# A graph attention layer: four stretches of the sorted edges side by side in each group, joined afterwards

### What is the reference?

```python
q = (x @ Wq).reshape(n, H, DQK)                 # H = 8 heads of 16
wk = mlp2(edge_features, k_w1, k_b1, k_w2, k_b2)
wv = mlp2(edge_features, v_w1, v_b1, v_w2, v_b2)
k = tensor_product(x_dst, edge_sh, wk, Cqk).reshape(-1, H, DQK)
v = tensor_product(x_dst, edge_sh, wv, Cv).reshape(-1, H, DV)
attn = jnp.einsum('ehd,ehd->eh', q[edge_src], k)
amax = jax.ops.segment_max(attn, edge_src, num_segments=n)
ex = jnp.exp(attn - amax[edge_src])
denom = jax.ops.segment_sum(ex, edge_src, num_segments=n)
alpha = ex / (denom[edge_src] + 1e-16)
upd = jax.ops.segment_sum(v * alpha[..., None], edge_src, num_segments=n)
```

### What was edited?

The sorted edges are cut into four stretches of 202 tiles, and group g takes tile g of each. The logits of the four tiles are written to four quadrants of 32 partitions, 128 columns wide, and are scanned there, so each scan carries a stretch of its own. The exponentials are made on 128 columns straight from the transposed logits in PSUM, together with a scale factor per stretch, and multiply the transposed values in PSUM. GpSimd scales one column per stretch, at a window shifted by the stretch's number. After the loop join_streams brings the nodes that two stretches share to one maximum, and copies the four parts into acc_out. The diff, cut to its core:

```diff
+SPAN = G
+PIECES = 4
+PIECE = NP // PIECES
+ACCW = NP + PIECE
...
+            def exponentials(g, p):
+
+                act.wait_ge(et_ps, g + 1)
+                if not (is_first(g, 0) or is_first(g, 1)):
+                    act.wait_ge(added, STEPS * (g - 1))
+                nc.scalar.activation(et[p][:], b_attn[:, 0:P + TG], ACT.Exp).then_inc(et_sb, 1)
...
-                    act.wait_ge(ex_sb, g)
-                    for t in range(TG):
-                        mine = slice(t * COLG, (t + 1) * COLG)
-                        nc.scalar.copy(ex_packed[mine, :], ex[q][mine, t * P:(t + 1) * P]).then_inc(packed, 1)
-                    act.wait_ge(vt_ps, g)
-                    nc.scalar.copy(vt[:], b_hid_vt[:].rearrange("p (t c) -> p t c", t=TG)).then_inc(vt_sb, 1)
-                    act.wait_ge(et_ps, g)
-                    nc.scalar.copy(et[:], b_wv_den[:, 0:TG * COLG].rearrange("p (t c) -> p t c", t=TG)).then_inc(et_sb, 1)
...
+                pool.wait_ge(et_sb, g + 1)
                 pool.wait_ge(sum_sb, COPIES * (g + 1))
                 pool.wait_ge(low_ready, (KC - 1) * (min(g + 4, G) if isinstance(g, int) else g + 4))
+                pool.sem_inc(pool_go, 1)
                 if not is_first(g, 0):
                     pool.wait_ge(added, STEPS * g)
-                pool.sem_inc(pool_go, 1)
-                first_col = sb["acc_den"][:, :, bass.ds(bases[0], 1)]
-                pool.tensor_tensor(first_col, first_col, factor, ALU.mult).then_inc(added, 1)
+                    pool.sem_inc(pool_go, 1)
                 for t in range(TG):
-                    pool.wait_ge(added, STEPS * g + t + 1)
-                    if t == TG - 1:
-                        pool.wait_ge(topped, min(g + 3, G) if isinstance(g, int) else g + 3)
+                    first_col = sb["acc_den"][:, :, t:][:, :, bass.ds(bases[t], 1)]
+                    factor = et[p][:, P + t:P + t + 1].unsqueeze(1).to_broadcast([P, 2, 1])
+                    pool.tensor_tensor(first_col, first_col, factor, ALU.mult).then_inc(added, 1)
+                for t in range(TG):
+                    pool.wait_ge(added, STEPS * g + TG + t)
                     pool.sem_inc(pool_go, 1)
-                    window = sb["acc_den"][:, :, bass.ds(bases[t], P)]
+                    window = sb["acc_den"][:, :, t:][:, :, bass.ds(bases[t], P)]
                     pool.tensor_tensor(window, window, sums[p][:, :, t, :], ALU.add).then_inc(added, 1)
...
-                sp.dma_start(mask[p][:, 0:GE], dram["dst_step"][bass.ds(g * GE, GE)].partition_broadcast(P)
-                             ).then_inc(mask_in[p], 16)
+                for t in range(TG):
+                    sp.dma_start(mask[p][t * COLG:(t + 1) * COLG, 0:P],
+                                 dram["dst_step"][bass.ds(g * GE + t * P, P)].partition_broadcast(COLG)
+                                 ).then_inc(mask_in[p], 16)
...
                     last_part(g, p).then_inc(k_ps, 1)
+                if has_two(g):
+                    prepare(*in_two(g, n, p))
+                if front:
                     split_product(b_v, "L2_Cv", g, p, False).then_inc(v_ps, 1)
-                if back:
-                    pe.wait_ge(vx_ready, g)
-                    if next:
-                        pe.wait_ge(hid_sb, 2 * (g + 2) - 1)
-                    for t in range(TG):
-                        mm = nc.tensor.transpose(b_hid_vt[:, t * P:(t + 1) * P], vx[:, t * P:(t + 1) * P], sb["ident"][:])
-                    mm.then_inc(vt_ps, 1)
-                if front:
                     pe.wait_ge(u_ready, g + 1)
                     if next:
                         pe.wait_ge(hid_sb, 2 * (g + 2))
-                    nc.tensor.matmul(b_attn[:], sb["head_sum"][:], u[:], start=True, stop=True).then_inc(attn_ps, 1)
+                    else:
+                        pe.wait_ge(et_sb, g)
+                    for t in range(TG):
+                        mm = nc.tensor.matmul(b_attn[t * COLG:(t + 1) * COLG, 0:P], sb["head_sum"][:, 0:COLG],
+                                              u[:, t * P:(t + 1) * P], start=True, stop=True)
+                    mm.then_inc(attn_ps, 1)
+                    pe.wait_ge(vw_ready, g + 1)
+                    if not next:
+                        pe.wait_ge(vx_ready, g)
+                    for t in range(TG):
+                        mm = nc.tensor.transpose(b_hid_vt[:, t * P:(t + 1) * P], vw[p][:, t * P:(t + 1) * P],
+                                                 sb["ident"][:])
+                    mm.then_inc(vt_ps, 1)
+                if next:
+                    pick_q(*after(g, n, p))
+                if front:
+                    pe.wait_ge(shifted, g + 1)
+                    nc.tensor.transpose(b_attn[:, 0:P], below[:], sb["ident"][:])
+                    pe.wait_ge(spread_out, g + 1)
+                    nc.tensor.matmul(b_attn[:, P:P + TG], sb["alike"][:], spread[:], start=True, stop=True
+                                     ).then_inc(et_ps, 1)
                 if back:
                     if front:
                         pe.wait_ge(w_sb, 2 * (g + 1))
                     else:
                         pe.wait_ge(sum_sb, COPIES * (g - 1))
-                    pe.wait_ge(packed, TG * g)
-                    nc.tensor.transpose(b_wv_den[:, 0:P], ex_packed[:], sb["ident"][:]).then_inc(et_ps, 1)
-                if next:
-                    pick_q(*after(g, n, p))
-                if has_two(g):
-                    prepare(*in_two(g, n, p))
-                if back:
-                    pe.wait_ge(vt_sb, g)
+                    pe.wait_ge(vx_ready, g)
                     pe.wait_ge(onehot_ready, g)
                     for t in range(TG):
-                        nc.tensor.matmul(b_wk_sum[:, t * P:(t + 1) * P], vt[:, t, :], onehot[q][:, t, :],
+                        nc.tensor.matmul(b_wk_sum[:, t * P:(t + 1) * P], vx[q][:, t, :], onehot[q][:, t, :],
                                          start=True, stop=True)
-                    pe.wait_ge(et_sb, g)
                     for t in range(TG):
-                        mm = nc.tensor.matmul(b_wv_den[t * COLG:(t + 1) * COLG, t * P:(t + 1) * P], et[:, t, :],
-                                              onehot[q][:, t, :], start=True, stop=True)
+                        mm = nc.tensor.matmul(b_wv_den[t * COLG:(t + 1) * COLG, t * P:(t + 1) * P],
+                                              et[q][:, t * COLG:(t + 1) * COLG], onehot[q][:, t, :], start=True, stop=True)
                     mm.then_inc(sum_ps, 1)
...
             def weigh(g, p):
 
-                dve.wait_ge(ex_sb, g + 1)
-                dve.wait_ge(vw_ready, g + 1)
-                if not is_first(g, 0):
-                    dve.wait_ge(vt_ps, g)
-                dve.tensor_tensor(vx[:], ex[p][:, 0:GE], vw[p][:], ALU.mult).then_inc(vx_ready, 1)
+                dve.wait_ge(et_sb, g + 1)
+                dve.wait_ge(vt_ps, g + 1)
+                if not (is_first(g, 0) or is_first(g, 1)):
+                    dve.wait_ge(sum_ps, g - 1)
+                per_head = et[p][:, 0:P].rearrange("p (t j) -> p t j", t=TG)[:, :, 0:H]
+                dve.tensor_tensor(vx[p][:].rearrange("p t (d h) -> p t d h", h=H),
+                                  b_hid_vt[:].rearrange("p (t d h) -> p t d h", t=TG, h=H),
+                                  per_head.unsqueeze(2).to_broadcast([P, TG, DH, H]), ALU.mult).then_inc(vx_ready, 1)
 
             def maxima(g, n, p):
 
                 q = 1 - p
                 dve.wait_ge(attn_ps, g + 1)
-                dve.wait_ge(mask_in[p], 16 * (n + 1))
-                dve.tensor_tensor_scan(run[p][:], mask[p][:, 0:GE], b_attn[:], run[q][:, GE - 1:GE],
+                dve.wait_ge(mask_in[p], 16 * TG * (n + 1))
+                dve.tensor_tensor_scan(run[p][:], mask[p][:, 0:P], b_attn[:, 0:P], run[q][:, P - 1:P],
                                        ALU.add, ALU.max).then_inc(ran, 1)
                 dve.wait_ge(ran, g + 1)
-                dve.tensor_tensor_scan(backward(top, GE), backward(mask[p], GE + 1), backward(run[p], GE), LOWEST,
+                dve.tensor_tensor_scan(backward(top, P), backward(mask[p], P + 1), backward(run[p], P), LOWEST,
                                        ALU.add, ALU.max).then_inc(topped, 1)
                 dve.wait_ge(topped, g + 1)
-                if not (is_first(g, 0) or is_first(g, 1)):
-                    dve.wait_ge(added, STEPS * (g - 2) + 1)
-                dve.tensor_tensor(ex[p][:, 0:GE], b_attn[:], top[:], ALU.subtract).then_inc(shifted, 1)
-
-                dve.scalar_tensor_tensor(out=ex[p][:, GE:GE + 1], in0=run[q][:, GE - 1:GE], scalar=top[:, 0:1],
-                                         in1=zero[:], op0=ALU.subtract, op1=ALU.min).then_inc(shifted, 1)
+                dve.tensor_tensor(below[:], b_attn[:, 0:P], top[:], ALU.subtract).then_inc(shifted, 1)
+                dve.scalar_tensor_tensor(out=fall[:], in0=run[q][:, P - 1:P], scalar=top[:, 0:1],
```

(214 more changed lines are left out.)

37 lines of the change are left out of this document (12 added, 25 removed).

### What did one profiled run look like?

One profiled execution on the slowest core, in us unless ns is written; L12 is line 12 of the kernel. 1 busy time (PEld: TensorE's weight loads), 2 busy tenths in 40 slices (PEclk: granted clock), 3 DMA queues, 4 the chain that ended last, 5 costly groups with the idle time before them and its releaser, 6 DMA issues. The chain is left out here.

```text
span 4749.0 us, 93479 instructions
## 1 busy us (share of the span) xinstructions
PE 4159.9 (88%) x21268; PEld 2933.5 (62%) x21268; DVE 3671.3 (77%) x7892; ACT 2762.9 (58%) x7136; POOL 2268.4 (48%) x2659
## 2 busy tenths in 40 slices
PE   4999879699999999999999999999987777777776
PEld 2444444566666666666666666666665666666665
DVE  8999755499999999999999999999973555555554
ACT  3888600288888888888888888888861100000000
POOL 2000000255555555555555555555531777777774
PEclk9999879699999999999999999999995555555555
DMA  2222145488877888778877878877751333333332
GB/s 87 108 85 105 81 187 215 109 174 171 174 171 171 172 170 173 171 172 172 172 171 170 173 174 173 173 170 172 171 113 31 78 76 76 77 76 76 78 76 47
DMA packets 576478, 639.81 MB, mean 135 GB/s; under 512 B 204472, under 2 KB 416248, under 8 KB 572482
## 3 DMA queue, kind: packets, MB, share of 16 engines
q1 hardware_dynamic: 517362, 554.10, 48.9%
q0 software_dynamic: 52288, 81.11, 8.7%
q10 hardware_dynamic: 6736, 3.53, 0.3%
HBM read 584.50 MB, written 53.94 MB: 134 GB/s over the span
## 5 line engine op out<-in xcount | busy, mean ns | idle before, releaser
L1337 POOL DMA_INDIRECT attn_rows<-x_twice,attn_idx x808 | 865.2, 1071 | 284.6 <-issue 261.8
L1717 POOL DMA_INDIRECT msg_rows<-a_rows,msg_idx x808 | 780.2, 966 | 366.8 <-issue 217.7
L1359 POOL TENSOR_TENSOR acc_den<-acc_den,attn_sums 128x256 f32 x808 | 552.3, 684 | 581.3 <-DVE attn_top L1603 442.9
L1756 PE MATMUL msg_at_dst<-msg_bwin,msg_pick 128*128 128x64 f32 x1616 | 397.6, 428 | 269.7 <-DVE msg_pick L1782 249.5
L1695 ACT ACTIVATE msg_msg<-msg_pre 128x256 f32<-128x256 f32 x202 | 84.1, 417 | 942.5 <-DVE msg_pre L1796 942.5
L1756 PEld LDWEIGHTS msg_at_dst<-msg_bwin,msg_pick 128*128 128x128 f32 x1616 | 359.8, 328 | 350.1 <-DVE msg_pick L1782 325.6
L1565 DVE TENSOR_TENSOR attn_z<-attn_xt,attn_sh 128x512 f32<-128x512 f32 x808 | 539.5, 688 | 36.2 <-ACT attn_xt L1252 12.9
L1570 DVE TENSOR_TENSOR attn_z_lo<-attn_z,attn_z_hi 128x512 fp32r<-128x512 f32 x808 | 558.7, 691 | 0.2
L1275 ACT CAST attn_z_hi<-attn_z 128x512 fp32r<-128x512 f32 x808 | 500.5, 619 | 81.1 <-DVE attn_z L1565 69.4
L1796 DVE TENSOR_TENSOR msg_pre<-msg_rows,msg_at_dst 128x256 f32<-128x256 f32 x202 | 85.1, 421 | 438.5 <-DMA msg_rows<-a_rows,msg_idx 438.5
L1361 POOL MEMSET acc_den<- 128x6656 f32 x1 | 5.6, 5644 | 853.9 <-POOLq L93 853.9
(11 more groups left out here) (288 smaller groups left out, 10235.1 us busy)
## 6 DMA issues: line engine op xcount, KB each, us to landing
attn_sh<-in_edge_sh SPq DMA_DIRECT2D x404, 640.0 KB, 8.1
attn_qwin<-q_rows SPq DMA_DIRECT2D x808, 64.0 KB
counts<-chunk SPq DMA_DIRECT2D x15, 3100.0 KB, 9.4
chunk_late<-counts SPq DMA_DIRECT2D x15, 3100.0 KB, 10.5
attn_dst<-dst_near SPq DMA_DIRECT2D x202, 128.0 KB
attn_feat<-in_edge_feat SPq DMA_DIRECT2D x404, 64.0 KB
attn_mask<-dst_step SPq DMA_DIRECT2D x202, 128.0 KB
msg_dst<-dst_near SPq DMA_DIRECT2D x202, 128.0 KB, 2.9
```

The source lines that it names most:

```text
L1337: pool.indirect_dma_start(rows[p][:, t, :], None, dram["x_twice"], bass.IndirectOffsetOnAxis(ap=idx[p][:, t:t + 1], axis=0)).then_inc(rows ...
L1359: pool.tensor_tensor(window, window, sums[p][:, :, t, :], ALU.add).then_inc(added, 1)
L1717: pool.indirect_dma_start(rows[p][:, t, :], None, dram["a_rows"], bass.IndirectOffsetOnAxis(ap=idx[p][:, t:t + 1], axis=0)).then_inc(rows_ ...
L1756: mm = nc.tensor.matmul(at_dst[p][:, t * D:(t + 1) * D], pick[p][:, t, :], bwin[p][:, t, :], start=True, stop=True)
```

### How long did it take before?

| | before |
|---|---|
| time, median of 3 runs | 4768.04 us |
| span of the profiled execution (no separate time is listed for it) | 4749.0 us |
| TensorE (PE) busy | 4159.9 us, 88% |
| VectorE (DVE) busy | 3671.3 us, 77% |
| ScalarE (ACT) busy | 2762.9 us, 58% |
| GpSimd (POOL) busy | 2268.4 us, 48% |
| 1150 to 3400 us (attention loop): PE, DVE, ACT, POOL busy of 2250 us | 2179.91, 2065.82, 1883.73, 1250.25 |
| granted TensorE clock in that stretch | 1.00 |

### What happened to the run time?

Slower: a run takes 2.2% more time than it did.

| | before | after |
|---|---|---|
| time, median of 4 runs | 4770.2 us (4764.09 to 4776.25) | 4873.53 us (4869.62 to 4883.65) |
| ratio to before, 95% interval | 1 | 1.0222 (1.0207 to 1.0236) |
| span of the profiled execution | 4749.0 us | 4872.6 us |
| PE, DVE, ACT, POOL busy | 88%, 77%, 58%, 48% | 85%, 69%, 48%, 48% |
| mean granted TensorE clock | 0.853 | 0.851 |

The change makes the kernel 2.2% slower, about 103 us. VectorE and ScalarE are busy for less of the time, and the time is longer all the same. The clock is not the reason: it was granted in full (1.00) from 1150 to 3400 us, in the loop, in both.

The account below looks back on a forecast made before the run. The prediction took the attention loop to be held by TensorE and VectorE at once. From 4768 us, 202 slightly shorter groups take 8 us and the serial join adds 32, giving 4792 us, within 4730 to 4850.

Parts of the forecast that it names:

- the new group is about 12.85 us: Attention loop: one group, TensorE's work plus new waits, falls from 12.89 to about 12.85 us; 202 groups gain some 8 us.
- TensorE's work at 12.1 us: Attention loop: TensorE's own work per group falls from about 12.5 us to 12.1 us.
- the waits at 0.6 to 0.8: Attention loop, TensorE per group: about 0.5 us waiting for vw, plus 0.1 to 0.3 us for each stretch's factor.
- A lighter VectorE gives back little: Attention loop: nearly 2 us leaves VectorE, but TensorE's own work of about 12.5 us a group limits the gain.
- The head sum on 32 columns: TensorE in the attention loop: four products of 32 columns take 0.43 us against 1.12 us, minus 0.6 us.
- the small product with the matrix "alike": TensorE in the attention loop: this added product costs about 0.2 us a group.
- TensorE's wait for the weighted values vw: Attention loop: the four transposes need vw, so TensorE waits about 0.5 us after the short head sum.
- a small extra behind the wait: Attention loop: query product covers the scans; three small operations behind them, for each stretch's factor, cost 0.1 to 0.3 us.
- the faster case that it named: Attention loop: vw wait hides behind the head sums, group falls to 12.5 us, 4721 us with the join; chance faster 0.32.
- The join, 32 us: After the attention loop: a new serial stage of small operations, copies and register loads costs about 32 us.
- The copies, put at 18 us: Joining stage: 3,328 and twelve times 832 columns copied on two engines, at 512 columns in 0.68 us, take 18 us.
- The 25 small operations, put at 5 us: Joining stage: some 25 small operations, at 0.2 us each, as part of its about 32 us.

### Why was the prediction wrong?

It foresaw 4792 us (4730 to 4850), slower by the cost of the joining stage after the loop; measured were 4873.53 us, 2.2% over the kernel before. The direction was right, the size was not: 70 us of the loss lie in the attention loop, which was to get 8 us shorter.

- **The main cause was missing from it: the mask load cut into four DMAs.** The prediction counted only the work of the computing engines and never asked what the loads cost SyncE. Four quadrants by four DMAs take 1.87 us to issue instead of 0.33, ahead of the loads of the next group's edge harmonics (sh) in the same queue. Those then come late: VectorE, whose product z needs them, waited 68.9 us for them over 2,200 us of the loop, before 7.6; ScalarE and TensorE wait behind it, and the group grew from 12.97 to 13.32 us, 70 us in all. It is shown both ways: with the quadrants of the mask loaded by one DMA the changed kernel took 4780.81 us instead of about 4854 (its ratio of 1.0222, on the 4748.47 us that the kernel before took beside it), and its group 12.97 us; and the kernel before, with nothing but its mask cut into four DMAs, went from 4748.47 to 4858.74 us.
- **The step that failed:** "the new group is about 12.85 us", a sum of TensorE's work and its new waits with the loads put at nothing; measured were 13.32 us. Once the mask is one DMA the group takes 12.97 us, which is near it, but that sum holds only as long as every load arrives in time, and in the kernel before there was little time to spare: its z already waited for sh 16 times in 170 groups.
- **That the sum comes so near 12.97 us is in part luck.** It put TensorE's work at 12.1 us and the waits at 0.6 to 0.8. With the mask loaded by one DMA TensorE's waits were 88.2 us in 170 groups, 0.52 a group, which leaves some 12.45 us of work: the work was put too low by about 0.35 us, the waits too high by some 0.2.
- **A lighter VectorE gives back little: right.** VectorE fell from 77% to 69% busy; with the load in time the group was 12.97 us, the same as before the change.
- **The head sum on 32 columns, -0.6 us, and the small product with the matrix "alike", which turns the change of each stretch's maximum into columns of factors, +0.2 us: right.** The head sum takes 0.42 us instead of 1.12, and 0.24 us pass from the start of the product with "alike" to that of the sums (2508.54 to 2508.78).
- **TensorE's wait for the weighted values vw, 0.5 us: there, 0.52 us, but not the price.** It was filled by moving the query product into it, and the time stayed, with four mask DMAs (1.0228 against 1.0222 of the time before) and with one (4778.02 against 4780.81 us). The path runs through VectorE's chain from vw over the two scans to spread, the operand of the product with "alike", which starts 0.05 us after spread ends whether that wait is filled or not; the prediction had that chain as a small extra behind the wait, and it is the thing that holds the group. So the faster case that it named, 12.5 us a group once the wait is hidden, could not come about by hiding that wait: with the load in time and the wait filled, the loop was still 12.97 us a group.
- **The join, 32 us: the term was oversized**, 25.4 us by the profile. The copies, put at 18 us, took 15.5: VectorE copies 3,328 columns in 1.89 us, where the pace of a product of two operands gave 4.4, and ScalarE, at 2.97 us, sets the end. The 25 small operations, put at 5 us, took 9.5, of which 2.76 are a wait for a load that the prediction did not have. The some 9 us that its 32 leave for register loads did not show: 0.3 us pass from the last copy to the next layer.

Of the 103 us, loop and join explain 95; 5.7 more lie ahead of the loop and are not explained. That the loss comes from the issues alone, and not also from a slower transfer of sh in the changed kernel, rests on the single DMA with the same rows and bytes; the changed kernel's profile has no landing time of sh. In the kernel before, with its mask cut into four, it stayed at 7.8 us.

### What carries over to other kernels?

When a transfer is cut into smaller ones to suit a new layout, count the issues of its queue as well as the bytes, and look at what stands behind it in program order: a quarter of the bytes in four DMAs cost 1.5 us of issue here, and a load with little time to spare paid for it. Before a wait is filled with other work, follow the path that runs beside it; if the chain that starts at the same event ends later still, nothing is won. And a load that arrives just in time is one more limit to be priced beside the engines, even if its queue is idle for a third of the time: here SyncE stood still 745 of 2,200 us.

### What did the runs show of the hardware?

One DMA that spreads four rows over four quadrants of partitions, by an access pattern with a repeat in the middle, took 0.62 us to issue, against 1.87 us for four DMAs of one quadrant each, and the plain one for all partitions 0.33 us. The Trainium skill (Trainium Kernel Development and Optimization, Key Constraints) says that DMAs issued from several engines run on the same DMA engines, and that issuing from several "only saves the sequencer's issue time". Here merging the four loads into one, which saves 1.25 us of issue a group, was worth some 73 us, so the runs agree that issue time is a cost worth saving. That another queue for the mask would do as much was not tried.

A copy of 3,328 f32 columns within SBUF took 1.89 us on VectorE and 2.97 us on ScalarE, while a product of 512 columns took 0.69 us on VectorE: 0.57 and 0.89 ns a column for the copies, 1.35 for the product. Part of that is the length: a copy of 832 columns took VectorE 0.59 us, 0.71 ns a column.
